# A decoder layer: scores moved into the head's own step, the stages behind them one step closer

## What was changed

In `group`, the scores of head t are issued in step t behind v's product, the output product is that of head t-2 instead of t-3, and the column sums are those of head t-1 instead of t-2. The lists of ScalarE and VectorE follow: exponentials and row maximum of head t stand in step t, the high and low parts and the weighing one step closer. The tail has one stage less to finish, and the last head's values go to buffers of the transposed input, which is no longer read then (`xT_hi[:, 0]`, `xT_lo[:, 0]`).

```diff
--- before.py
+++ after.py
@@ -561,26 +561,23 @@
 
             def group(kind, g, last):
                 for t in range(HEADS):
-                    if runs(kind, t - 3):
-                        vals_high(g, t - 3)
+                    if runs(kind, t - 2):
+                        vals_high(g, t - 2)
                     save_qk(g, t, 0)
                     read_bank(kind, g, (t, 0))
-                    if runs(kind, t - 2):
-                        probs_high(g, t - 2)
                     save_qk(g, t, 1)
+                    if runs(kind, t - 1):
+                        probs_high(g, t - 1)
                     read_bank(kind, g, (t, 1))
                     read_bank(kind, g, (t, 2))
-                    if runs(kind, t - 1):
-                        exps(g, t - 1)
                     if t == HEADS - 1 and not last:
                         xT_high(g + 1)
                     save_v(g, t)
                     if kind == "first" and t == 0:
                         prep_high(1)
+                    exps(g, t)
                     if kind == "first" and t % 2 == 1 and t // 2 + 2 < PAIRS:
                         prep_high(t // 2 + 2)
-                    if t == HEADS - 1 and last:
-                        probs_high(g + 1, -2)
                     read_bank(kind, g, (t, 3))
 
             def tail(g):
@@ -604,15 +601,18 @@
                     nc.scalar.activation(ln3_hi[:, :, 2 * s * P:(2 * s + 2) * P],
                                          src[:, :].rearrange("p (c t) -> p c t", c=KC), ACT.Copy).then_inc(tail_hi, 1)
 
-                vals_high(g, -3)
+                def vals_high_last():
+                    act.wait_ge(vals_ready, END)
+                    act.wait_ge(v_done, END)
+                    nc.scalar.activation(xT_hi[:, 0], v_sb[:, -1 % VBUF], ACT.Copy).then_inc(vals_hi_ready, 1)
+
+                vals_high(g, -2)
                 read_conv(10)
-                exps(g, -1)
-                vals_high(g, -2)
                 probs_high(g, -1)
                 read_conv(11)
                 read_conv(12)
                 read_conv(13)
-                vals_high(g, -1)
+                vals_high_last()
                 read_conv(14)
                 read_conv(15)
                 read_ln2(0, bank_s)
@@ -807,13 +807,13 @@
 
             def group(kind, g, last):
                 for t in range(HEADS):
-                    if runs(kind, t - 3):
-                        weigh(g, t - 3)
                     if runs(kind, t - 2):
-                        row_inverse(g, t - 2)
-                        divide(g, t - 2)
+                        weigh(g, t - 2)
+                    if runs(kind, t - 1):
+                        row_inverse(g, t - 1)
+                        divide(g, t - 1)
                     if kind != "first":
-                        if t == 3:
+                        if t == 2:
                             sum_x2(g - 1, 0)
                             sum_x2(g - 1, 1)
                         if t > 0:
@@ -823,16 +823,15 @@
                         if t == 13:
                             ln_normalise(2, g - 1, x2, 1)
                     read_bank(kind, g, (t, 0))
-                    if runs(kind, t - 3):
-                        vals_low(g, t - 3)
                     if runs(kind, t - 2):
-                        probs_low(g, t - 2)
+                        vals_low(g, t - 2)
+                    if runs(kind, t - 1):
+                        probs_low(g, t - 1)
                     read_bank(kind, g, (t, 1))
-                    if runs(kind, t - 1):
-                        row_max(g, t - 1)
+                    read_bank(kind, g, (t, 2))
                     if t == HEADS - 1 and not last:
                         xT_low(g + 1)
-                    read_bank(kind, g, (t, 2))
+                    row_max(g, t)
                     if kind == "first":
                         if t % 2 == 0 and 2 <= t // 2 + 1 < PAIRS:
                             prep_low(t // 2 + 1)
@@ -865,19 +864,15 @@
 
             def tail(g):
 
-                row_inverse(g, -2)
-                divide(g, -2)
-                weigh(g, -3)
-                probs_low(g, -2)
-                row_max(g, -1)
-                vals_low(g, -3)
                 weigh(g, -2)
                 row_inverse(g, -1)
                 divide(g, -1)
                 vals_low(g, -2)
                 probs_low(g, -1)
                 weigh(g, -1)
-                vals_low(g, -1)
+                dve.wait_ge(vals_hi_ready, END)
+                nc.vector.tensor_tensor(xT_lo[:, 0], v_sb[:, -1 % VBUF], xT_hi[:, 0].bitcast(F32),
+                                        ALU.subtract).then_inc(vals_lo_ready, 1)
 
                 sum_x2(g - 1, 0, True)
                 x2_moments(g - 1, 0)
@@ -1022,9 +1017,10 @@
                 if h == 0:
                     after(pe, x2_summed, 2 * g)
                 pe.wait_ge(vals_lo_ready, n + 1)
+                hi, lo = (xT_hi[:, 0], xT_lo[:, 0]) if signal_halves else (vals_hi, vals_lo)
                 for b in range(NB):
                     s = slice(b * P, (b + 1) * P)
-                    last = three(bank_o[b // 2][:, (b % 2) * DM:(b % 2 + 1) * DM], vals_hi[:, s], vals_lo[:, s],
+                    last = three(bank_o[b // 2][:, (b % 2) * DM:(b % 2 + 1) * DM], hi[:, s], lo[:, s],
                                  wo_hi[:, h], wo_lo[:, h], h == 0 and b % 2 == 0, h == HEADS - 1 and b % 2 == 1)
                     if signal_halves and b % 2 == 1:
                         last.then_inc(tail_att, 1)
@@ -1125,18 +1121,15 @@
                     write_bank(kind, g, (t, 0))
                     project_qk(kind, g, t, 1)
                     write_bank(kind, g, (t, 1))
-                    if runs(kind, t - 1):
-                        scores(g, t - 1)
                     write_bank(kind, g, (t, 2))
                     project_v(kind, g, t)
                     if t == HEADS - 1 and not last:
                         transpose_next_x(g + 1)
-                    if runs(kind, t - 3):
-                        output_product(kind, g, t - 3)
+                    scores(g, t)
                     if runs(kind, t - 2):
-                        column_sums(g, t - 2)
-                    if t == HEADS - 1 and last:
-                        scores(g, t)
+                        output_product(kind, g, t - 2)
+                    if runs(kind, t - 1):
+                        column_sums(g, t - 1)
                     write_bank(kind, g, (t, 3))
 
             def tail(g):
@@ -1164,12 +1157,10 @@
 
                 late_conv(10)
                 late_conv(11)
-                column_sums(g, -2)
-                output_product("tail", g, -3)
                 late_conv(12)
+                output_product("tail", g, -2)
+                column_sums(g, -1)
                 late_conv(13)
-                column_sums(g, -1)
-                output_product("tail", g, -2)
                 late_conv(14)
                 output_product("tail", g, -1, True)
                 late_conv(15)
```

## The computation

```python
def attn(x, w_qkv, w_o):                      # 16 sequences of 128 tokens, 16 heads of 128
    qkv = einsum('bsh,hf->bsf', x, w_qkv).reshape(b, s, 3, N_HEADS, D_HEAD)
    q, k, v = ...                             # (b, head, token, d)
    scores = einsum('bhqd,bhkd->bhqk', q, k) / sqrt(D_HEAD)
    probs = softmax(scores, axis=-1)
    values = einsum('bhqk,bhkd->bhkd', probs, v)   # v times the column sums of probs
    return einsum('bsf,fh->bsh', heads_joined(values), w_o)
x = x + attn(layernorm(x), w_qkv, w_o)
x = x + xattn(ctx, ctx, layernorm(x), ssm_kernel, D, 8)   # causal convolution of products of ctx, gated
x = x + layernorm(x) @ binarized(weight).T + bias
```

## Where the time went without the edit

| | us |
|---|---|
| Time, median of 3 runs (lowest, highest) | 566.37 (565.66, 568.94) |
| The profiled execution: its time | 564.9 |
| The profiled execution: its span | 563.1 |
| TensorE busy (PE) | 545.1 (97%) |
| VectorE busy (DVE) | 390.0 (69%) |
| ScalarE busy (ACT) | 326.4 (58%) |
| GpSimd busy (POOL) | 134.7 (24%) |
| TensorE idle at the first q product in one place, ended by "issue" | 2.3 |
| One step's starts on TensorE: q, k, scores, v | 340.71, 342.09, 343.45, 344.26 |

### One profiled run, no edit

The page is one execution under the profiler, slowest core; times in us unless marked ns, Lnnn a source line. Parts: engine busy times, 40 slices in busy tenths (PEclk is TensorE's granted clock), DMA queues, the critical chain, the costliest instruction groups (busy, mean ns, idle before and its releaser), DMA issues.

```text
span 563.1 us, 9856 instructions
## 1 busy us (share of the span) xinstructions
PE 545.1 (97%) x3322; PEld 481.9 (86%) x3322; DVE 390.0 (69%) x727; ACT 326.4 (58%) x955; POOL 134.7 (24%) x201
## 2 busy tenths in 40 slices
PE   8999999999999999997999999999999999999866
PEld 6888888988988888886988888889888888899755
DVE  5588676654767997653576888664466898745695
ACT  3777776565666666464566666556556666556300
POOL 4433394440100006122010003523000003522002
PEclk9999999999999999999999999999999999999999
DMA  8898562213222322232222132214112222220001
GB/s 266 255 357 321 176 208 95 76 43 107 76 68 67 97 74 73 75 112 81 76 71 63 60 109 74 76 38 151 51 62 76 75 76 76 70 82 2 1 0 37
DMA packets 42835, 55.63 MB, mean 99 GB/s; under 512 B 3328, under 2 KB 26272, under 8 KB 42656
## 3 DMA queue, kind: packets, MB, share of 16 engines
q1 hardware_dynamic: 42784, 54.97, 29.6%
HBM read 44.45 MB, written 12.61 MB: 101 GB/s over the span
## 4 chain that ended last, share of the span: by engine, by line
PE 91%; DVE 5%; issue 1%; ACT 1%; DMA 0%; POOL 0%; ACTq 0%; DVEq 0%
PE bank_s L1002 10%; PE bank_o L952 5%; PE bank_o L954 5%; PE bank_q L952 5%; PE bank_o L953 5%; PE bank_q L954 5%; PE bank_v L954 5%; PE bank_v L952 5%; PE bank_q L953 5%; PE bank_v L953 5%; PE bank_k L952 5%; PE bank_k L954 5%; PE bank_k L953 5%; PE bank_x L1073 3%; PE bank_c L1011 3%; PE bank_c L1013 3%
## 5 line engine op out<-in xcount | busy, mean ns | idle before, releaser
L410 POOL TENSOR_TENSOR shared<-ctx_T 128x256 f32<-128x256 f32 (+7 forms) x128 | 67.0, 558 | 229.5 <-DVE ln L731 161.4
L504 ACT ACTIVATE probs<-bank_s,neg_max 128x128 f32<-128x128 f32 x256 | 90.7, 369 | 53.2 <-DVE neg_max L671 53.2
L695 DVE TENSOR_TENSOR v_sb<-bank_c,v_sb 128x512 f32<-128x512 f32 x64 | 44.2, 691 | 61.3 <-PE bank_c L1013 61.3
L687 DVE TENSOR_TENSOR probs_lo<-probs,probs_hi 128x512 fp32r<-128x512 f32 x64 | 51.6, 807 | 35.9 <-ACT probs_hi L512 35.7
L952 PE MATMUL bank_o<-wo_hi,vals_hi 128*128 128x256 f32 x256 | 72.2, 282 | 0.8 <-DVE vals_lo L699 0.8
L954 PE MATMUL bank_o<-wo_hi,vals_lo 128*128 128x256 f32 x256 | 71.8, 280 | 0.0
L953 PE MATMUL bank_o<-wo_lo,vals_hi 128*128 128x256 f32 x256 | 71.7, 280 | 0.0
L522 ACT ACTIVATE vals_hi<-v_sb 128x512 fp32r<-128x512 f32 x64 | 40.3, 630 | 51.4 <-DVE v_sb L695 45.8
L1002 PEld LDWEIGHTS bank_s<-arena 128*128 128x128 f32 x512 | 65.5, 191 | 3.3
L1002 PE MATMUL bank_s<-arena 128*128 128x128 f32 x512 | 67.4, 274 | 0.0
L671 DVE TENSOR_REDUCE neg_max<-bank_s 128x4 f32<-128x512 f32 x64 | 44.1, 689 | 33.3 <-PE bank_s L1002 32.7
(11 more groups left out here) (167 smaller groups left out, 1284.8 us busy)
## 6 DMA issues: line engine op xcount, KB each, us to landing
w_hi<-split_weights SPq DMA_DIRECT2D x48, 256.0 KB, 2.6
w_lo<-split_weights SPq DMA_DIRECT2D x48, 256.0 KB, 2.9
w_raw<-in_L_attn_w_qkv SPq DMA_DIRECT2D x32, 128.0 KB, 3.4
split_weights<-w_hi SPq DMA_DIRECT2D x16, 256.0 KB, 3.0
split_weights<-w_lo SPq DMA_DIRECT2D x16, 256.0 KB, 4.2
arena<-in_x SPq DMA_DIRECT2D x8, 256.0 KB, 4.3
shared<-in_L_attn_w_qkv SPq DMA_DIRECT2D x8, 256.0 KB, 4.2
shared<-in_L_attn_w_o SPq DMA_DIRECT2D x8, 256.0 KB, 5.1
```

The costliest lines, as they stand in the source:

```text
L410: last = nc.gpsimd.tensor_tensor(o, k_i, k_j, ALU.mult)
L504: last = nc.scalar.activation(probs[:, b], bank_s[:, b * SEQ:(b + 1) * SEQ], ACT.Exp, bias=neg_max[:, h % 2, b:b + 1], accum_out=row_sum[: ...
L687: nc.vector.tensor_tensor(probs_lo[:, h % 2], probs[:, :, :], probs_hi[:, h % 2].bitcast(F32), ALU.subtract).then_inc(probs_lo_ready, 1)
L695: nc.vector.tensor_tensor(v, bank_c[:, :], v, ALU.mult).then_inc(vals_ready, 1)
```

## Measured

New time over old: 1.0151, so slower.

The changed kernel takes 576.32 us (median of 4 runs, 574.69 to 576.71), where the kernel before beside it took 567.54 us: a ratio of 1.0151 with a 95% interval of 1.011 to 1.0193. It is slower by 8.8 us. The profiled execution of after took 576.71 us with a span of 574.2 us, 11.1 us longer than the span profiled of before. (Most timed executions of before show a mean granted clock of 0.994 to 0.997, and its profiled ones 0.999, so the two spans differ by more than the medians.)

The account below looks back on a forecast made before the run. The prediction took TensorE to bound the kernel and summed 4.2 us of held scores plus 0.6 us at the start minus 0.3 us at the tail to 4.5 us slower: 570.6 us, range 565.5 to 575.5.

Parts of the forecast that it names:

- The tail: Last heads' work: two late convolutions fill in, the values' chain stays; about 1.1 us waiting left, a gain of 0.3 us.
- the start: First heads: the first row maximum stands behind weight preparation, adding about 0.6 us.
- a cost put at nothing: All of TensorE's order: products are only reordered, none removed, so loss comes only from new waits; no size given.
- scores held in the steps behind the heavy additions: Steps 7 and 10's additions delay weighing and saves, stalling scores 0.7 us, twice in each of three groups: 4.2 us.
- faster rival: ScalarE and VectorE absorb later scores, tail waits and part of loop entry's issue gap vanish: 563.3 us; chance of faster 0.11.

## Looking back

### Why the prediction missed

The forecast was slower, 570.6 us with a range of 565.5 to 575.5; the kernel took 576.32 us beside 567.54 us. The direction was right, and the size was not: the forecast added up a loss of 4.5 us, and the change cost 8.8 us by the medians and 11.1 us by the spans of the two profiled executions. (On the 566.37 us measured before, 4.5 us more are 570.9 us and not 570.6; that slip is small.)

**The main cause.** TensorE is the bounding engine and the change gives it no less to do. It moved the scores away from a place where they covered other engines' work and to a place where they depend on it. Three new groups of waits made the loss: at a shared PSUM bank that is written twice in a row (5.9 us, the largest), behind heavy additions on VectorE (4.6 us), and at the start of the kernel (4.1 us). With v's product put between the two writes, one of the additions moved one step later and the first row maximum put ahead of the weight preparation, the changed kernel took 562.66 us instead of 576.32 us, and TensorE idled for 0.07 us in a window of 129 us instead of 2.73 us.

**What failed: a cost put at nothing.** The prediction said that the change only reorders products, so that a loss can come only from new waits, and then looked for new waits at the scores' new place alone. It never asked what stood behind the scores at their old place. There they ran between two writes of one PSUM bank, which ScalarE or VectorE has to empty in between. Without them TensorE waits 0.50 us in step 13 and 1.13 us or more in step 14 of a group of 16 steps; the steps grew by 0.7 and 1.2 to 1.3 us, 5.9 us in three groups. With v's product in that place they went back from 11.14 and 11.10 us to 10.43 and 9.73 us. Reading the bank earlier on ScalarE and VectorE, with TensorE's order left as changed, gave back only 1.2 us, so the order of those two lists is the smaller part. A wait of the same kind, 0.8 us for a convolution's read, stands in step 15 of the last group; no run removed it.

**What failed as well: the start was sized at 0.6 us and cost about 4.1 us.** The reason given (the first row maximum stands behind weight preparation) was right, and the first wait was 0.76 us. The prediction left out that the column sums of head 0 follow one step sooner as well, behind a division that took 1.72 us there: a second wait of 1.21 us. In the profiled execution the granted clock then stood at 0.53 from 22.4 to 26.0 us, about 1.5 us more. With the row maximum ahead, steps 1 and 2 took 13.0 us instead of 16.49 us. The clock need not have fallen in every execution: three of the four of the changed kernel show a mean clock of 0.997 and took 575.99 to 576.71 us; the fourth shows 0.999 and took 574.69 us.

**What held: scores held in the steps behind the heavy additions.** The prediction said that on ScalarE the high part of the values and the saves of q and k, behind a late weighing (v times the column sums) on VectorE, hold the scores by 0.7 us in two steps of three groups, 4.2 us in all. This held: steps 8 and 11 grew by 0.77 us each, 4.6 us, and the weighing stood 2.38 us into the step (2.4 were forecast). With one addition moved behind the division the two steps gave back 4.0 us. What the reading rests on is that ScalarE takes its list in order: the q save at 351.81 us waited behind the high part of the values, though its product had ended near 349.7 us. The Trainium skill says the same of ScalarE, VectorE and GpSimd, that their queues are strict first-in first-out (PSUM — Partial Sum Buffer, "Engine vs sequencer instructions"), and for ScalarE the trace agrees.

**The tail.** About 1.1 us of waiting was forecast where there had been 1.41 us; it was 1.01 us. No run tested the reason given for it.

**The loop passage.** Where TensorE goes from the first pass of the loop to the second, the kernel before has a gap of 2.3 and 1.0 us with no releaser named. The prediction counted part of it for its faster rival only and put it at nothing in its sum. It went: the two steps there take 18.34 us instead of 22.07 us, an unforeseen gain that hides part of what the forecast missed. Both profiles of the kernel before have the gap (2.29 and 2.09 us on TensorE), and none of the six profiles of changed programs does. It does not look like a wait for data: ScalarE stood idle for 2.46 us at the same place before the high part of the values, whose input VectorE had finished almost 3 us earlier. The gap goes with the fetching of instructions. In the kernel before 14 instruction packets move from 250 to 387 us, in the passage and the second pass of the loop, four of them by 258 us, where the gap is; in the changed kernel none moves from 250 to 397 us, which holds its second pass. These 14 are the whole difference between the 51 and 37 packets of the two programs. The Trainium skill says that a taken branch whose target lies outside the pages of instructions at hand forces a fetch, and the engine stalls (Runtime: NRT & Kernel Launch, "Instruction fetch mechanics"). The traces agree so far as packets move at this place in the kernel with the gap and none in the changed one without it; they do not show which fetch was waited for. Why the reordered program fetches nothing in that pass was not tried and stays open.

Put together from the two traces: start +4.1, steps 8 and 11 +4.6, steps 13 and 14 +5.9, the last group's step 15 +0.8, the first group's step 15 +0.3, tail -0.4, loop passage -3.7: +11.6 us. The many steps that are 0.01 to 0.06 us shorter add up to -0.5 us, and the spans differ by 11.1 us.

### What to carry to other kernels

An instruction of the bounding engine has two roles at its place: it waits for what it needs, and it covers what the next one needs. Before moving it, look at the instruction behind its old place as well, above all where one bank is written twice. In this kernel the bounding engine had 0.07 us of idle time in 128 us of its steady state, so a stage taken out of the software pipeline had nothing to win there; what it took away was slack, and the steps with the longest side work showed it.

### What was not expected of the hardware

The fall of TensorE's granted clock after an idle stretch was not the same each time. With TensorE busy for 1.43 to 1.48 us of 3.40 us at the start, the clock in the next 3.6 us was 0.53 in the profile of the changed kernel and 0.57 in that of the run with one addition moved a step later, and 1.00 in those of the runs with v's product between the writes and with the bank read earlier; steps 1 and 2 took about 1.5 us longer where it fell. At about half of full speed, the lower of the two levels (1.2 GHz), a product of 512 columns shows 0.63 us instead of 0.39. What decides between the two is not shown by these traces.
